# Moving the work of one batch out of a kernel's serial end and under its last attention

**Profile.** How to read it: one execution, slowest core, us unless ns; L and a number is a source line. 1 busy time by engine, 2 the same in 40 slices (tenths; PEclk the granted TensorE clock), 3 DMA queues, 4 the chain that set the end, 5 groups by cost and what they waited for, 6 DMA issues and landing times. The chain is left out here.

```text
span 342.4 us, 4085 instructions
## 1 busy us (share of the span) xinstructions
PE 294.4 (86%) x1446; PEld 119.5 (35%) x1452; DVE 226.8 (66%) x251; ACT 231.3 (68%) x354; POOL 53.6 (16%) x43
## 2 busy tenths in 40 slices
PE   8789999899877777777899989776898899997886
PEld 3556533334222212222323434212334344443232
DVE  2873387678988879889340136656689999994201
ACT  5558676525488888888777659765696798982280
POOL 9400330128200000000000104210037000000300
PEclk9999899989999999999999999989999999999999
DMA  7930900051510220120000004410013620000001
GB/s 244 423 153 17 349 3 0 23 173 66 186 52 15 64 63 22 45 64 4 1 2 2 0 0 133 130 61 0 0 60 127 184 63 0 2 0 0 0 3 67
DMA packets 10472, 23.98 MB, mean 70 GB/s; under 512 B 1680, under 2 KB 1808, under 8 KB 9936
## 3 DMA queue, kind: packets, MB, share of 16 engines
q1 hardware_dynamic: 10448, 23.66, 20.4%
HBM read 17.50 MB, written 8.13 MB: 75 GB/s over the span
## 5 line engine op out<-in xcount | busy, mean ns | idle before, releaser
L1484 ACT ACTIVATE prob<-ps 128x512 f32<-128x512 f32 x128 | 70.0, 595 | 23.1 <-PE ps L589 20.6
L1109 DVE TENSOR_TENSOR prob<-prob,bias_k_exp 128x2048 f32<-128x2048 f32 x32 | 73.8, 2342 | 17.2 <-ACT prob L1460 16.7
L1027 DVE TENSOR_REDUCE mx<-ps 128x2 f32<-128x1024 f32 x64 | 76.8, 1222 | 12.3 <-PE ps L574 12.3
L1460 ACT ACTIVATE prob<-ps 128x1024 f32<-128x1024 f32 x64 | 63.1, 1026 | 20.0 <-PE ps L623 11.9
L642 PE MATMUL ps<-prob,vx 128*32 128x512 f32 x512 | 68.9, 611 | 2.0 <-DVE prob L1109 1.9
L589 PE MATMUL ps<-qg,kg 32*128 32x512 f32 x112 | 28.0, 488 | 17.0 <-ACT prob L1484 15.7
L623 PE MATMUL ps<-qg,kg 128*128 128x512 f32 x112 | 37.2, 436 | 2.1 <-DMA kg<-split_k 1.7
L623 PEld LDWEIGHTS ps<-qg,kg 128*128 128x128 f32 x112 | 18.1, 188 | 29.9 <-ACT prob L1460 16.1
L589 PEld LDWEIGHTS ps<-qg,kg 32*128 32x128 f32 x112 | 11.1, 181 | 49.3 <-ACT prob L1484 36.8
L574 PE MATMUL ps<-kg,qg 32*128 32x512 f32 x112 | 28.0, 495 | 0.3
L1576 POOL TENSOR_SCALAR state_b<-state,gate_b 128x512 f32<-128x512 f32 x8 | 12.7, 1587 | 86.1 <-DVE state L947 86.0
(11 more groups left out here) (197 smaller groups left out, 369.8 us busy)
## 6 DMA issues: line engine op xcount, KB each, us to landing
qg<-split_q SPq DMA_DIRECT2D x14, 256.0 KB, 2.7
kg<-split_k SPq DMA_DIRECT2D x56, 64.0 KB, 2.4
weights<-weights_in SPq DMA_DIRECT2D x1, 2116.0 KB, 14.1
weights<-weights_in SPq DMA_DIRECT2D x1, 1536.0 KB, 9.5
bias_k<-bias_by_key SPq DMA_DIRECT2D x1, 1024.0 KB, 17.5
weights<-bias_by_query SPq DMA_DIRECT2D x1, 1024.0 KB, 4.9
split_q<-rows_q SPq DMA_DIRECT2D x2, 512.0 KB, 7.8
split_k<-rows_k SPq DMA_DIRECT2D x2, 512.0 KB, 8.3
```

What stands on the lines that cost most here:

```text
L1027: V.tensor_reduce(dst, ps[:, max_bank(p):max_bank(p) + 2, :], AX.X, ALU.max).then_inc(s["a_max"], 1)
L1109: V.tensor_tensor(four, four, bk_exp[:, kt, :].unsqueeze(1).to_broadcast([P, HG, T]), ALU.mult).then_inc(s["dv_biased"], 1)
L1460: A(prob[:, 2 * n % NPROB:2 * n % NPROB + 2, :], score_pair(n), ACT.Exp).then_inc(s["b_exp"], 2)
L1484: A(prob_of(e), ps[:, score_bank(v, e), :], ACT.Exp).then_inc(s["b_exp"], 1)
```

**Old kernel.**

| | before |
|---|---|
| time, median of 3 runs (lowest to highest) | 346.54 us (344.9 to 352.1) |
| time of the profiled execution; its span | 344.36 us; 342.4 us |
| granted TensorE clock, mean | 0.985 |
| busy PE / DVE / ACT / POOL | 294.4 / 226.8 / 231.3 / 53.6 us |

**Task.**

```python
def _L3_cond_ref(x, cond_BD, attn_bias, ...):        # H = 16 heads, DH = 8, DFF = 512
    g1, g2, s1, s2, sh1, sh2 = ...                   # from silu(cond_BD) @ ada_w.T + ada_b
    h = _ln(x) * (s1 + 1.0) + sh1
    q, k, v = split(h @ qkv_w.T + bias)              # per head
    q = q * rsqrt(sum(q * q).clip(1e-24)) * exp(min(scale_mul, log(100)))
    k = k * rsqrt(sum(k * k).clip(1e-24))
    attn = softmax(q @ k.T + attn_bias)
    x = x + (attn @ v @ proj_w.T + proj_b) * g1
    h = _ln(x) * (s2 + 1.0) + sh2
    return x + (gelu(h @ fc1_w.T + fc1_b) @ fc2_w.T + fc2_b) * g2
```

**Modification.** Batch 1's early steps are placed at other tiles, and the key and query scaling is regrouped. In the first attention, the projection of row group 2 (`project(1, 0)`) goes from the products between the two attentions to a place under the first one's last tiles (in `batch0_under_waves`). Batch 0's last projection, update, norm and first MLP products are placed at tiles 99 to 137 of the last attention; its second products are placed between the last steps of batch 1. The third pair of score banks is no longer used, since those banks hold batch 0's work. The filler products (`keep_warm`) are fewer.

```diff
         def score_pair(m):
-            return ps[:, (slice(4, 6), slice(2, 4), slice(0, 2))[score_set(m)], :]
+            return ps[:, (slice(4, 6), slice(2, 4))[m % 2], :]
...
                         m = e // 2
-                        users = [n for n in range(m) if score_set(n) == score_set(m)]
-                        if e % 2 == 0:
-                            if users:
-                                pe.wait_ge(s["b_exp"], 2 * users[-1] + 2)
-                            if m == 26:
-                                pe.wait_ge(att[1]["v_ready"], TT * B)
-                                pe.wait_ge(att[1]["qf"], 4)
+                        if e % 2 == 0 and m >= 2:
+                            pe.wait_ge(s["b_exp"], 2 * m - 2)
...
-                        project(1, 0)
                         center(6, 0)
                         spread(NR - 1)
                         variance(6, 0)
-                        project(1, 1).then_inc(s["proj"], 1)
+                        project(1, 1).then_inc(att[a]["proj"], 1)
...
-                        keep_warm(4, 3)
...
-                            if e == 3:
-                                batch1_second(0)
-                                batch1_second(1)
-                            if e == 5:
-                                batch1_second(2)
-                                batch1_second(3)
-                            if e == 9:
+                            if e in (3, 7):
+                                batch1_second((e - 3) // 2)
+                                batch1_second((e - 3) // 2 + 1)
+                            if e == 11:
                                 center(6, 1)
-                            if e == 13:
+                            if e == 17:
                                 variance(6, 1)
-                            if e == 19:
+                            if e == 23:
                                 queries_and_keys(1)
-                            if e in (25, 27):
-                                block_sum(1, (e - 25) // 2)
-                            if e == 31:
+                            if e in (27, 29):
+                                block_sum(1, (e - 27) // 2)
+                            if e == 41:
                                 l3_values(1)
                             if e >= back and (e - back) % 4 == 0:
                                 values((e - back) // 4)
-                            if e % 32 == 19 and 3 <= i < NG:
-                                turn_sums(i // 2 - 1)
-                            if e % 32 == 31 and 3 <= i < NG:
-                                spread(i // 2 - 1)
+                            r = e // 32 - 1
+                            if e % 32 == 17 and 0 <= r < NR - 1:
+                                turn_sums(r)
+                            if e % 32 == 27 and 0 <= r < NR - 1:
+                                spread(r)
+                            if e == 99:
+                                pe.wait_ge(att[1]["qf"], 4)
+                                pe.wait_ge(att[1]["v_ready"], TT * B)
+                                project(0, 0)
+                            if e == 101:
+                                project(0, 1).then_inc(att[a]["proj"], 1)
+                            if e == 115:
+                                center(7, 0)
+                            if e == 121:
+                                variance(7, 0)
+                            if e == 133:
+                                mlp_first(3, 0, 0)
+                                mlp_first(3, 0, 1)
+                            if e == 137:
+                                pe.wait_ge(s["b_exp"], NE)
+                                mlp_first(3, 0, 2)
...
-                    keep_warm(WARM[1], 5)
                     if v == BOUNDED:
+                        second = mlp_second(3)
                         turn_sums(NR - 1)
+                        mlp_first(3, 0, 3)
+                        project(1, 0)
                         spread(NR - 1)
+                        second(0, 0)
+                        project(1, 1).then_inc(att[a]["proj"], 1)
+                        second(0, 1)
+                        center(7, 1)
+                        second(0, 2)
+                        variance(7, 1)
+                        second(0, 3).then_inc(s_m2, 1)
+                        keep_warm(3, branch_bank(5, 0))
+                        for j in range(4):
+                            mlp_first(3, 1, j)
+                        for j in range(4):
+                            last = second(1, j)
+                        last.then_inc(s_m2, 1)
```

On VectorE and ScalarE the same steps move to the tiles that answer to these, and batch 0's update, norm, square and root are added there:

```diff
                             if n == 3:
                                 norm(6, 1)
+                            if n == 5:
+                                clamp(1, 0)
                             if n == 6:
-                                for t in range(2):
-                                    clamp(1, t)
-                            if n == 8:
-                                for t in range(2):
-                                    scaled(1, t)
+                                clamp(1, 1)
+                                scaled(1, 0)
                             if n == 9:
+                                scaled(1, 1)
+                            if n == 11:
                                 values(1)
...
+                            if n == 24:
+                                update(5, 0, att[1]["proj"], 0)
+                            if n == 30:
+                                norm(7, 0)
...
-                            if n == 5:
+                            if n == 6:
                                 square(6, 1)
-                            if n == 7:
+                            if n == 8:
                                 root(6, 1)
                             if n == 11:
                                 squares(1)
-                            if n == 15:
-                                for t in range(2):
-                                    inverse_norm(1, t)
+                            if n == 14:
+                                inverse_norm(1, 0)
+                            if n == 20:
+                                inverse_norm(1, 1)
+                            if n == 57:
+                                square(7, 0)
+                            if n == 60:
+                                root(7, 0)
...
-                    copy_o(NR - 1)
                     if v == BOUNDED:
+                        tanh_table()
+                        hidden(3, 0, 0)
+                        copy_o(NR - 1)
+                        hidden(3, 0, 1)
+                        hidden(3, 0, 2)
                         widen(NR - 1)
+                        hidden(3, 0, 3)
+                        log_exp_table()
+                        square(7, 1)
+                        root(7, 1)
+                        tanh_table()
+                        for j in range(4):
+                            hidden(3, 1, j)
```

The head scale is folded into the exponential of the inverse norm as its bias (`qmul`), batch 0's first query operand is taken by VectorE instead of ScalarE (`first_operand`), and an identity copy of the queries stays for batch 1 alone:

```diff
-                    A(xn[:, b, :], ps[:, (4, 0)[b], :], ACT.Identity, bias=v1("l3_bq")).then_inc(s["rot"], 1)
+                    if b == 1:
+                        A(xn[:, 1, :], ps[:, 0, :], ACT.Identity, bias=v1("l3_bq")).then_inc(s["rot"], 1)
```

More of the change, by code:

```diff
@@ L165, in build @@
         bk_exp = sb("bias_k_exp", [P, TT, T])
-        qmul = sb("qmul", [P, 3])
+        qmul = sb("qmul", [P, 2])
         warm = sb("warm", [P, T], mybir.dt.bfloat16)
@@ L199, in build @@
         s_warm = sem("warm_zeros")
-        s_ones, s_qmul = sem("ones_rows"), sem("scale_clipped")
+        s_ones, s_qmul = sem("ones_rows"), sem("head_scale")
         att = []
@@ L211, in build @@
                     "qkv", "rot", "hi", "lo", "split_w0", "split_w1", "selected", "selected_hi", "first", "v_mm", "v_ready",
-                    "proj", "qf") + (("b1_out", "b1_rot") if a == 0 else ("qsum", "t1", "t2", "nrm", "q_scale", "ln"))}
+                    "proj", "qf") + (("b1_out", "b1_rot") if a == 0 else ("qsum", "t1", "t2", "nrm", "ln", "q_hi"))}
         BOUNDED = 2
@@ L244, in slot_bank @@
             return slot_of[v][kind, n] % BANKS
-        def score_set(m):
-            return m % 2 if m < 24 else (m - 24) % 3
         def score_pair(m):
-            return ps[:, (slice(4, 6), slice(2, 4), slice(0, 2))[score_set(m)], :]
+            return ps[:, (slice(4, 6), slice(2, 4))[m % 2], :]
         def score_bank(v, e):
             if v == BOUNDED:
-                return ((4, 5), (2, 3), (0, 1))[score_set(e // 2)][e % 2]
+                return ((4, 5), (2, 3))[e // 2 % 2][e % 2]
             return slot_bank(v, "score", e)
@@ L270, in branch_bank @@
         def branch_bank(k, b):
-            return {(3, 0): 3, (3, 1): 1, (4, 0): 2, (4, 1): 0}.get((k, b), b)
+            return {(3, 0): 3, (3, 1): 3, (4, 0): 2, (4, 1): 0, (5, 0): 0, (5, 1): 3, (6, 0): 2, (6, 1): 3}.get((k, b), b)
         def center_bank(n, b):
-            return {(5, 0): 4, (6, 0): 6, (5, 1): 7, (6, 1): 1}.get((n, b), b)
```

(114 more changed lines are left out.)

**After the run.** Faster: a run takes 2.9% less time than it did.

The kernel after takes 335.57 us (median of 4 runs, 334.75 to 338.44) against 346.85 us (4 runs): a ratio of 0.9708, 95% interval 0.9625 to 0.979. The profiled execution took 334.75 us, its span is 332.9 us, 9.5 us under that of before.

The account below looks back on a forecast made before the run. It took VectorE, full from 262 to 304 us, and the 32.1 us serial chain after the last bias product as bounds. Minus 7, plus 2.5, minus 1 and minus 3.5 summed to minus 9: 337.5 us, within 331 to 343.5.

Parts of the forecast that it names:

- the full stretch: Last attention, 262 to 304 us, VectorE full: batch 0's added work and the third score set given up cost plus 2.5 us.
- batch 1's places: Last attention, 217 to 262 us: steps placed two to ten score tiles later take a fifth of VectorE's 16.4 us idle, minus 3.5.
- The serial tail behind the last bias product: After the last bias product: batch 0's projection, norm and half of both MLP passes leave the 32.1 us chain, minus 7 us.
- Less work between the two attentions: Between the attentions: a projection, an identity copy and four filler products go, minus 1 us.
- The case against: Full stretch of the last attention: two score sets can't feed VectorE, giving back 11 us, for 348 us; no separate chance given.

**Why the prediction was right, and where its steps were off.**

**The main cause.** The kernel is faster because batch 1's products (of its centre, variance, queries, keys, block sums and values), which stand among the first score tiles of the last attention, stand later in TensorE's program, where what they wait for is done. Before, TensorE stood 8.7 us in front of five of them (2.4 us for the queries' bias copy, 2.4 for the norm, 1.7 for the square, 1.1 twice), and the score tiles behind came late to ScalarE and VectorE. In two of the five, 3.5 us, what ended the wait was a PSUM bank coming free and not an operand: the bias copy and the clamp of the queries' sums read the bank that the block sum and the values then write. After, none of these waits is left, and the first 13 of VectorE's 32 products with the bias exponentials take 38.4 us instead of 48.3, on the same 38 us of TensorE work. With batch 1's steps back at the old tiles on all engines the ratio to before was 0.9973 (0.9913 to 1.0033); with TensorE's new places added to that, 0.9769 (0.9683 to 0.9855), the first 13 products took 40.3 us and the kernel 338.54 us. With only TensorE's places put back into the kernel after they took 50.7 us, part of it at a lower clock (0.87 against 0.96), and the kernel 346.89 us, as slow as before (ratio 0.9997, 0.995 to 1.0043). The Trainium skill ("PSUM — Partial Sum Buffer", section "Engine vs sequencer instructions") says that matmuls start and complete in program order; the trace agrees, since no score product passed one of the waiting products.

**The total was right by luck, through two errors of opposite sign.** Minus 9 us was forecast; the spans fell 9.5 us, the medians from 346.85 to 335.57. Of the terms, the full stretch came out 4.2 us worse than forecast and batch 1's places 6.4 us better:

- *The serial tail behind the last bias product, minus 7:* about right. It fell from 32.15 to 25.80 us, minus 6.3. But with two score sets the tail move as a whole gained nothing that the times show: with batch 1's steps at their old tiles and the tail move kept, the ratio to before was 0.9973, and with the tail put back and the new places kept, 336.85 us (0.9679), within the interval of the whole change. With a third score set for pairs 28 to 47 it may pay: 333.08 us (331.78 to 333.49), against 335.73 us (334.07 to 337.20) with the tail put back and a third set; the intervals of the ratios overlap.
- *Full stretch (the other 19 bias products), plus 2.5:* mis-sized; it measured plus 6.7 (44.98 to 51.64 us). The forecast gave VectorE's added update and scale 1.5 us, and they took it: its busy time was 46.50 us, and 44.96 without batch 0's work. The step that failed is that most of batch 0's 3.4 us of products "hides" in a stretch that VectorE fills, so that these products and the lost score set together cost 1 us; they cost some 4.4. TensorE was almost as full as VectorE: 42.3 us busy of 45.0 before, 49.1 of 51.6 after. VectorE's idle time before the products rose from 0.7 to 4.7 us. Without batch 0's work the stretch took 48.0 us with two score sets and 45.7 with three: 3.6 us are batch 0's work, VectorE's 1.5 and 2.1 more of its idle time, 2.3 the lost set, and 0.7 came with the new places. That the 2.1 us are due to TensorE's products, and not to batch 0's steps on ScalarE, is argued from how full TensorE was; no run tried it.
- *Batch 1's later places (the first 13 bias products), minus 3.5:* mis-sized; it measured minus 9.9. The guess was a fifth of VectorE's 16.4 us of idle time; 11.7 of them went. What should have been summed are TensorE's own waits in that window: 8.7 us, and 38.3 us busy, make 47.0 of its 48.3 us, so TensorE was the limit there and every wait counted whole. The mechanism, TensorE queueing behind batch 1's steps, was right.
- *Less work between the two attentions, minus 1:* none of it reached the last attention's start, 217.09 us against 217.00. TensorE began its first scores 0.8 us earlier (212.94 against 213.71), but the first exponential waited behind ScalarE's four MLP functions and a table load and began at 215.04 against 214.96.
- *The case against, two score sets that can't feed VectorE, 11 us back:* it acts, but at 1.3 to 2.3 us of the stretch: with a third set for pairs 28 to 47 the late stretch took 50.3 instead of 51.6 us, and with the tail put back 45.7 instead of 48.0. The first of these, at 333.08 us (ratio 0.9582, 0.9512 to 0.9651), may be better than the kernel after; the intervals overlap, and it stays open.

**What to carry to other kernels.**

In a program that an engine works through in order, look up each of its waits in the stretch: if busy time and waits add up to the stretch, the engine is the limit there, and a product moved behind the moment its operand is ready and its bank is free can give the whole wait back; here moves of two to ten tiles took away 8.7 us of waits and shortened the stretch by 9.9 us. Work taken out of a serial tail is only a gain if the engine that takes it on has slack where it lands: 6.3 us left this tail, and 6.7 came up in the attention, 3.6 of them for the moved work and 2.3 for the PSUM banks that it took from the score tiles. So add up every engine of the target stretch, not only the fullest.

**What the runs showed of the hardware.**

Waiting can also cost clock. With TensorE's old places put back into the kernel after, TensorE waited 2.4 us ahead of 242.13 us and had waited 2.1 and 2.6 us before that; the products behind took twice as long. Timeline and window of that run (the window's clock is the third number from the end):

```profile
242.13 2.05 PE L526 MATMUL ps<-xc,weights 128*128 128x512 f32 x2 [2.44 <-ACT xn L1405]
244.11 1.93 PE L635 MATMUL ps<-prob,vx 128*32 128x512 f32 x8
...
249.04 1.07 PE L635 MATMUL ps<-prob,vx 128*32 128x512 f32 x8
```

```profile
243.00:248.00 5.00, 5.00 (x15) 1.52 (x13) 0.69 (x1) 0.72 (x1) 0.00 (x0) 0.50 0.00 0
```

The granted clock was 0.50, the 1.2 GHz level, from 243 to 248 us, and the eight value instructions took 1.93 us against 1.07 five us later. The Trainium skill ("TensorE: Matmul & The Clock Gate", section "What's actually happening") says that the clock follows how busy TensorE has lately been; this trace agrees. Not every such wait lowered it: in the kernel before TensorE also waited 2.4 us ahead of the same product, at 239.03 us, and the granted clock stayed 1.00 from 236 to 246 us. The clock isn't what separates the two profiled kernels, whose early stretches both ran at 0.96.

In the kernel after, GpSimd's scalar addition on `state_b` took 1.56 us alone and 5.65 us from 221.19 us on, when two of VectorE's bias products, 4.49 us, ran back to back from 221.01. The Trainium skill ("SBUF — State Buffer", section "SBUF: two separate sides") says that VectorE's instructions with two SBUF inputs and GpSimd's reading ones lock each other out; this duration agrees with it. The next bias product, begun at 225.65 us while the addition still ran, took 2.46 us against 2.28, so a lock the other way round, of VectorE by GpSimd, isn't shown here. Nothing waited for the addition.
